# Routing order, zero rows and the last stage's additions rearranged in a cross-attention and mixture-of-experts kernel

**Trace summary.** The page is one execution under the profiler, slowest core; times in us unless marked ns, Lnnn a source line. Parts: engine busy times, 40 slices in busy tenths (PEclk is TensorE's granted clock), DMA queues, the critical chain, the costliest instruction groups (busy, mean ns, idle before and its releaser), DMA issues.

```text
span 945.2 us, 26594 instructions
## 1 busy us (share of the span) xinstructions
PE 606.5 (64%) x7097; PEld 492.4 (52%) x7097; DVE 749.0 (79%) x2245; ACT 569.6 (60%) x1468; POOL 588.0 (62%) x618
## 2 busy tenths in 40 slices
PE   3666665766566771103999999999999999600000
PEld 2555554555445661003887778788878788400000
DVE  7688888788888878631888888888888888569998
ACT  5876776877678773422777777777777777400000
POOL 3026777676766677860677777677777777733342
PEclk9855555555565555555999999999999999855555
DMA  9536565655555336994777777777777777399995
GB/s 268 147 93 202 196 189 174 201 186 180 185 175 174 108 120 201 309 285 120 214 226 226 228 223 226 209 227 221 227 229 225 215 226 223 121 356 355 345 340 207
DMA packets 137822, 202.76 MB, mean 215 GB/s; under 512 B 50576, under 2 KB 114064, under 8 KB 133584
## 3 DMA queue, kind: packets, MB, share of 16 engines
q1 hardware_dynamic: 106960, 119.24, 43.9%
q0 software_dynamic: 26112, 77.63, 22.1%
q10 hardware_dynamic: 4608, 4.20, 1.3%
HBM read 114.07 MB, written 86.93 MB: 213 GB/s over the span
## 4 chain that ended last, share of the span: by engine, by line
PE 37%; DVE 12%; issue 2%; DMA 1%; POOL 1%; ACT 1%; DVEq 0%; SPq 0%; ACTq 0%; POOLq 0%
PE gu_ps L1032 18%; PE y_ps L1053 9%; PE xT_ps L1021 6%; DVE yv L1174 4%; PE hT_ps L1043 3%; DVE xs L1181 3%; DVE yv L1177 2%; DVE ysum L1179 2%; DMA yl<-ytab 1%; POOL ytab L1191 0%; DVE yb L1154 0%; DVE hf L1139 0%; ACT hb L1091 0%; DVE xT L1121 0%; DMA ytab<-yb,ids 0%
## 5 line engine op out<-in xcount | busy, mean ns | idle before, releaser
L1191 POOL DMA_INDIRECT ytab<-yb,ids x288 | 278.8, 968 | 125.3 <-issue 79.4
L949 POOL DMA_INDIRECT xg<-xrow,slots x256 | 257.1, 1004 | 148.6 <-issue 71.9
L1032 PE MATMUL gu_ps<-wgu,xT 128*128 x1728 | 192.1, 248 | 7.2 <-DVE xT L1121 0.9
L1032 PEld LDWEIGHTS gu_ps<-wgu,xT 128*128 128x128 f16 x1728 | 128.9, 97 | 66.9 <-issue 44.6
L522 ACT ACTIVATE pr<-sc,nmax 128x64 f32<-128x64 f32 x512 | 125.3, 340 | 2.2 <-DVE nmax L646 2.1
L1021 PE MATMUL xT_ps<-identh,xt 128*128 128x128 f16 x1152 | 88.7, 220 | 57.9 <-DMA xt<-xg 57.9
L1053 PE MATMUL y_ps<-wdn,hT 96*128 x864 | 118.1, 272 | 0.1
L1091 ACT ACTIVATE hb<-hf,wfac 128x192 f16<-128x192 f32 x144 | 65.5, 455 | 67.7 <-DVE hf L1139 67.7
L1021 PEld LDWEIGHTS xT_ps<-identh,xt 128*128 128x128 f16 x1152 | 74.9, 99 | 58.7 <-DMA xt<-xg 58.7
L1078 ACT ACTIVATE xT<-xT_ps 128x512 f16<-128x512 f16 x144 | 85.9, 597 | 30.1 <-PE xT_ps L1021 27.0
L1154 DVE COPY yb<-y_ps 128x512 f32<-128x512 f32 x144 | 98.4, 684 | 0.8 <-PE y_ps L1053 0.8
(11 more groups left out here) (174 smaller groups left out, 1058.5 us busy)
## 6 DMA issues: line engine op xcount, KB each, us to landing
xt<-xg SPq DMA_DIRECT2D x288, 152.0 KB
yl<-ytab SPq DMA_DIRECT2D x32, 1024.0 KB, 7.3
cdup<-in_ctx_dram SPq DMA_DIRECT2D x64, 128.0 KB, 3.8
stage<-in_L_ffn_w_gate_dram SPq DMA_DIRECT2D x16, 384.0 KB, 3.8
stage<-in_L_ffn_w_up_dram SPq DMA_DIRECT2D x16, 384.0 KB, 3.7
stage<-in_L_ffn_w_down_dram SPq DMA_DIRECT2D x16, 384.0 KB, 5.0
xg<-zrow SPq DMA_DIRECT2D x33, 152.0 KB, 3.2
ytab<-yb,ids POOLq DMA_INDIRECT x288
```

The costliest lines, as they stand in the source:

```text
L949: nc.gpsimd.indirect_dma_start(xg, bass.IndirectOffsetOnAxis(ap=slots[b][:, j % 2, c:c + 1], axis=0), xrow[:, j % XR, :], None).then_inc(s ...
L1032: last = nc.tensor.matmul(gu_ps[b][:, t * GU:(t + 1) * GU], xT[b][:, t, src + half, :], wgu[:, part, half, bass.ds(at, GU)], start=(i == 0 ...
L1191: nc.gpsimd.indirect_dma_start(ytab_all, bass.IndirectOffsetOnAxis(ap=ids[q % RI][:, t:t + 1], axis=0), yb[r][:, t, :], None).then_inc(yb_ ...
```

**Starting point.**

| what | us |
|---|---|
| median of 3 runs | 948.98 |
| the profiled execution's own time | 947.05 |
| its span in the profile | 945.2 |
| GpSimd's first scatter to `xg` starts / its last ends | 62.4 / 422.4 |
| the last routing operation of VectorE ends | 371.4 |
| the last list is written | 383.9 |
| the middle stage's first matmul / the last stage's first load is issued | 439.4 / 828.0 |
| first and last yv addition of the last stage start | 832.9 / 940.7 |
| one scatter to `xg`, mean | 1.004 |
| one f32 transpose of 128 x 128 on TensorE, clock mostly at half (L384) | 0.431 |
| yv <- yl addition on VectorE in the last stage, mean behind 855 us (0.69 at the least) | 1.155 |

**Computes.**

```python
def reference(x, ctx, g_xattn, g_ffn, gate_w, w_gate, w_up, w_down):
    # x, ctx: (64, 64, 256) f32; 16 heads of 16; 32 experts, 8 per token, inner width 96
    x = x + tanh(g_xattn) * mha(layernorm(x), ctx, ctx)          # causal softmax, heads of 16
    h = layernorm(x).reshape(4096, 256)
    probs = softmax(h @ gate_w)
    w, sel = top_k(probs, 8);  w = w / w.sum(-1)
    # each expert takes at most C = 2048 of its (token, expert) pairs
    y = (silu(xg @ w_gate) * (xg @ w_up)) @ w_down               # per expert, on gathered rows xg
    return x + tanh(g_ffn) * scatter_add(w * y)                  # eight rows per token are added
```

**Modification.** The zero rows now lie in front of each expert's rows, at a fixed place, and are written during the loop (two experts a step from step 4); an expert's last row tile reads the 128 rows that end with its last row, so `part_id` counts down and `alive` marks the tile's last rows. In the loop, pair 0 is routed earlier, and for the other pairs the turning of the marks and the ranks moves behind the values and scores. The weight maxima go in twos at odd steps, four pieces are split in the loop and 20 behind it (eight and 16 before). Loads are put in another order. Two operations of each variance chain become one, as do two of `cum_run`. At the start of the middle stage `down` of the first two pairs comes a step earlier. In the last stage TensorE adds rows 0 to 3 of a token by products with an f32 identity, VectorE adds rows 4 to 7 and TensorE's sum, and GpSimd adds nothing.

```diff
+            MAX_OF = {5 + 2 * i: range(2 * i, 2 * i + 2) for i in range(3 * NWP // 2)}
+            MAX_LAST, SHARED_AFTER, SCALES_AT = 27, 25, NT + 1
+            SPLIT_OF = {NT + 1: range(0, 2), NT + 2: range(2, 4)}
+            SPLIT_LAST = range(4, 3 * NWP)
...
-                    sp.dma_start(zeros_to(slice(E * EROWS, E * EROWS + P)), zrow[:, :]).then_inc(spare_out, 16)
+                    zeroed = 0
                     for k in range(STEPS):
-                        natural(k + 3)
-                        doubled(k + 3)
-                        taken = len(range(0, max(0, min(k - MAX_AT, 3 * NWP)))) + sum(len(SPLIT_OF.get(i, ())) for i in range(k))
+                        natural(k + 5)
+                        if k:
+                            doubled(k + 3)
+                        for i in range(3, len(LOADS)):
+                            if k == 2 * i - 5:
+                                load_x(i)
+                        taken = sum(len(MAX_OF.get(i, ())) + len(SPLIT_OF.get(i, ())) for i in range(k))
                         while loaded < min(6 * NWP, taken + RINGW):
                             stage_load(sp, loaded)
                             loaded += 1
-
-                    sp.wait_ge(list_step, 1)
-                    for e in range(E):
-                        row = nc.sync.value_load(pad_list[0:1, e:e + 1], min_val=0, max_val=E * EROWS - P)
-                        sp.dma_start(zeros_to(bass.ds(row, P)), zrow[:, :]).then_inc(pads_out, 16)
-                        if loaded < 6 * NWP:
-                            stage_load(sp, loaded)
-                            loaded += 1
-                    sp.wait_ge(spare_out, 16)
-                    sp.wait_ge(pads_out, 16 * E)
+                        if k >= 4 and zeroed < E:
+                            for e in range(zeroed, min(E, zeroed + 2)):
+                                sp.dma_start(xg[e * EROWS:e * EROWS + P, :].rearrange("(a b) r -> a (b r)", a=ZROWS), zrow[:, :]
+                                             ).then_inc(zeros_out, 16)
+                            zeroed += 2
+                    while loaded < 6 * NWP:
+                        stage_load(sp, loaded)
+                        loaded += 1
+                    sp.wait_ge(zeros_out, 16 * E)
                     for b in range(XR):
                         sp.wait_ge(scat[b], 16 * TOP_K * len(range(b, NT, XR)))
...
                         g, late = GROUP_OF.get(k), GROUP_OF.get(k - 1)
+                        if late == 0:
+                            places(0)
                         if has(k - 1):
                             turn_exp(k - 1, 0)
                             turn_exp(k - 1, 1)
-                        if late is not None:
-                            turn_marks(late)
+                        if g == 0:
+                            turn_x(0)
                         if has(k - 1):
                             values(k - 1)
-                        if late is not None:
-                            places(late)
+                        if g == 0:
+                            gate(0)
                         if has(k + 1):
                             scores(k + 1)
-                        if g is not None:
+                        if g == 0:
+                            turn_marks(0)
+                        if late:
+                            turn_marks(late)
+                        if g:
                             turn_x(g)
                         if has(k + 2):
                             turn_qk(k + 2)
-                        if g is not None:
+                        if g:
                             gate(g)
+                        if late:
+                            places(late)
 
                     pe.wait_ge(weigh_step, WEIGH * NG)
-                    nc.tensor.matmul(n_ps, cum_run[:, :], onesb[:, 0:1], start=True, stop=True)
-                    nc.tensor.matmul(nrow_ps, onesb[:, 0:1], cum_run[:, :], start=True, stop=True).then_inc(n_done, 1)
+                    for t in range(2):
+                        last = nc.tensor.matmul(n_ps, cum_run[:, t, :], onesb[:, 0:1], start=(t == 0), stop=(t == 1))
...
                         g, late = GROUP_OF.get(k), GROUP_OF.get(k - 1)
+                        if late == 0:
+                            marks(0)
                         if has(k - 1):
                             turned_exp(k - 1, 0)
                             turned_exp(k - 1, 1)
-                        if late is not None:
-                            marks(late)
+                        if g == 0:
+                            features(0)
                         if has(k):
                             exps(k)
-                        if late is not None:
-                            gate_exps(late)
-                        if g is not None:
+                        if g:
                             features(g)
+                        if late:
+                            marks(late)
+                        if late == 0:
+                            gate_exps(0)
                         if has(k):
                             spread_values(k)
                         if has(k + 2):
                             queries(k + 2)
                             keys(k + 2)
+                        if late:
+                            gate_exps(late)
                         if g is not None:
                             high(2 * g)
                             high(2 * g + 1)
@@ -598,11 +617,12 @@
...
+                    nc.scalar.activation(warm[:, :], warm[:, :], ACT.Silu)
...
-                        nc.vector.tensor_tensor(cum_run[:, :], cum_run[:, :], mk[:, 0, :], ALU.add).then_inc(weigh_step, 1)
+                        nc.vector.tensor_tensor(cum_run[:, :, :], cum_run[:, :, :], mk[:, :, :], ALU.add).then_inc(weigh_step, 1)
+                        dve.wait_ge(weigh_step, base + 8)
+                        nc.vector.tensor_scalar(slots[b][:, :, :], slot8[:, :, :], -1.0, None, ALU.add).then_inc(routed, 1)
                         dve.wait_ge(weigh_step, base + 10)
-                        nc.vector.tensor_scalar(slots[b][:, :, :], slot8[:, :, :], -1.0, None, ALU.add).then_inc(routed, 1)
-                        nc.vector.tensor_tensor(cum_run[:, :], cum_run[:, :], mk[:, 1, :], ALU.add).then_inc(weigh_step, 1)
-                        dve.wait_ge(weigh_step, base + 11)
...
                         g, late = GROUP_OF.get(k), GROUP_OF.get(k - 1)
+                        if late == 0:
+                            weigh(0)
                         if has(k - 1):
                             attend(k - 1)
+                        if g == 0:
+                            pick(0)
+                        if k == 2:
+                            second_stats(0)
                         if has(k + 1):
                             mask_max(k + 1)
-                        if late is not None:
+                        if late:
                             weigh(late)
...
+                    nc.vector.tensor_copy(row_list[:, :], rows_ps).then_inc(lists_made, 1)
...
-                    nc.gpsimd.iota(iota_slot[:, :], [[EROWS, E]], base=1, channel_multiplier=0).then_inc(iotas_set, 1)
+                    nc.gpsimd.iota(iota_slot[:, :], [[EROWS, E]], base=P + 1, channel_multiplier=0).then_inc(iotas_set, 1)
...
-                    nc.gpsimd.iota(iota_p[:, :], [[0, 1]], base=0, channel_multiplier=1).then_inc(iotas_set, 1)
+                    nc.gpsimd.iota(iota_p[:, :], [[0, 1]], base=P - 1, channel_multiplier=-1).then_inc(iotas_set, 1)
...
-                            sp.wait_ge(sum_step, 3 * (t - RC) + 2)
+                            sp.wait_ge(sum_step, 2 * (t - RC) + 1)
+                            sp.wait_ge(half_made, t - RC + 1)
...
-                        if q + 1 < PAIRS:
+                        if q + 1 < PAIRS and q not in (1, 2):
                             turn_rows(q + 1)
                         if 0 <= q - 1 < PAIRS:
                             turn_hidden(q - 1)
-                        if 0 <= q - 2 < PAIRS:
+                        if q in (1, 2):
+                            turn_rows(q + 1)
+                        if 1 <= q <= 2:
+                            down(q - 1, e[q - 1])
+                        elif 2 <= q - 2 < PAIRS:
                             down(q - 2, e[q - 2])
+
+                    pe.wait_ge(ident_copied, 1)
+                    pe.wait_ge(y_done, PAIRS)
+                    for t in range(NT):
+                        pe.wait_ge(yl_in[t % RC], 16 * (t // RC + 1))
+                        wait(pe, half_read, t - 1)
+                        for r in range(4):
+                            last = nc.tensor.matmul(y_ps[t % 2][:, 0, :], ident32[:, :], yl[t % RC][:, r, :],
+                                                    start=(r == 0), stop=(r == 3))
+                        last.then_inc(half_made, 1)
 
                 @block.scalar
                 def _(act):
@@ -1164,7 +1209,9 @@
```

(117 more changed lines are left out.)

74 lines of the change are left out of this document (33 added, 41 removed).

**Estimate beforehand.** GpSimd's scatters were taken to bound the first stage, TensorE the middle, DMA the last. First stage 10 + 9 + 16 + 4 - 3 = 36 us, last 3: 948.98 - 36 - 3 = 910 us, range 896 to 929.

**After the run.** Faster: a run takes 3.2% less time than it did.

The changed kernel took 917.63 us (median of 4 runs, 916.01 to 919.94) beside 948.51 us for the kernel before: a ratio of 0.9681, 95% interval 0.965 to 0.9712. That is 30.9 us less; 910 us was forecast, with 896 to 929 as the range. The profiled execution took 916.01 us, its span is 914.2 us.

A forecast was written before the change was run, and what follows sets the result against it.

The forecast's parts named there:

- The last stage is bound by DMA, share 0.98; I give it 3 us: Last stage: DMA bounds it at 349 GB/s, 3.4 us a tile; 3 us saved from VectorE's lag behind the last load.
- TensorE hides: Last stage: four f32 products of 256 columns at half clock take 3.4 us, just the pace of the DMA.
- Of 21.0 us of starving, 16 come back: First stage: a pair of tiles takes 18.5 us, below GpSimd's 20.6 for its scatters, so 16 us of slot starving go.
- loose ends: First stage: SyncE's and the table load's loose ends, counted as 4 us saved.
- The first scatter 9 us sooner: First stage: routing the first pair earlier brings the first scatter from 62.4 to near 53 us, 9 us less.
- Removing the zeros' tail saves 10 us: End of first stage: zeros are written during the loop, so some 10 us behind the last scatter go.
- The middle stage stays: Middle stage, 439 to 828 us: bound by TensorE, its work and order unchanged but for two pairs; no gain or loss counted.
- two pairs: Middle stage: the only exception to its work and order staying; no time was counted for them.
- The weight split: First stage: 20 pieces behind the lists instead of 16, ending between 392 and 404 us; may take 3 us back.

**Why the prediction's total came out and its parts did not.**

**The cause.** The 30.9 us have two main sources. One is the last stage: with its additions put back alone (GpSimd adds, TensorE doesn't) the kernel took 934.7 us, 17.1 us more than the changed kernel's 917.6. (The stage itself lost more, 20.8 us by the traces of before and after; the kernel with it put back also lacks GpSimd's stop at its start, told below, and its first stage ended 2.6 us sooner.) The other is the order of routing in the first stage: with it alone put back the kernel took 929.4 us, 11.8 us more. By the traces 4.4 us come from the zero rows no longer ending the first stage, and the middle stage took 6.3 us back: with its first pairs in the old order the kernel took 911.3 us. These add up to 27.0 us, and 3.9 stay open. These kernels and the changed one were timed in three series, each with the kernel before beside it; by the differences of their ratios to that kernel the parts are 18.3, 12.3 and -5.8 us of 948.5, and with the 4.4 they make 29.2. So part of the rest lies in comparing one series with another; whether the parts also act together was not settled.

**"The last stage is bound by DMA, share 0.98; I give it 3 us": wrong, 20.8 us by the traces.** VectorE was the bound. Three signs stood in the trace of before: VectorE was busy 14.10 of 15 us, it waited for a load only once (13.1 us, ahead of the first tile), and the same DMA moved 408 GB/s in a stretch of 9 us early in that stage. VectorE's four operations filled 3.2 us of each tile. A fifth load buffer in the kernel before changed nothing (946.2 beside 947.1 us), so the number of loads in flight wasn't the bound. The DMA share was the trap: with VectorE slowed by needless additions in the changed kernel, it read 1.01 at 379 GB/s, where it reads 1.02 at 422 GB/s without them. Without VectorE in the way the loads went at 420 GB/s and a tile took 2.82 us, not 3.48.

**What GpSimd cost.** It took 1.3 us per tile on its own, and stretched one of VectorE's additions from 0.69 to 1.56 us. On average it made VectorE's first addition 1.16 us long instead of 0.69 and its last operation 0.91 instead of 0.48: 0.9 us a tile, more than the one addition of 0.69 us that it spared VectorE. The same four operations without GpSimd beside them would be 2.3 us, and with GpSimd's addition done by VectorE as well 3.0 us; both are estimates from these rows, and no run had VectorE add alone. The nearest is the changed kernel with two needless additions by VectorE, 3.1 us of its work a tile, which took 3.17 us a tile. A needless addition by GpSimd, put beside the changed last stage, doubled VectorE's first addition (0.69 to 1.34 us), while the DMA still moved 408 to 416 GB/s in four of five windows and 378 in the fifth. The Trainium skill, "SBUF — State Buffer", section "SBUF: two separate sides", says that an operation of VectorE with two SBUF inputs and one of GpSimd that reads SBUF take one port pair as a lock, and that whoever comes second waits in full. The trace agrees: beside a GpSimd addition of 1.44 us that began 0.42 us sooner, VectorE's ended 0.54 us behind GpSimd's. The same section of the Trainium skill says that compute doesn't slow a DMA; the 408 to 416 GB/s of those four windows agree.

**"TensorE hides": right, but for a reason it didn't use.** Four f32 products at half clock were to take 3.4 us, just the pace of the loads. They took 1.99 us at a granted clock of 1.00 (2.4 GHz); the window from 822 to 830 us shows 0.79, those behind it 0.89 to 1.00. In the first tile, ahead of that rise, at a clock of 0.54, 3.8 us passed from the first product to VectorE's addition that waited for the last. At the forecast 3.4 us TensorE would have paced the tiles near the old 3.48 us, and nearly all of this stage's gain would have been lost.

**"Of 21.0 us of starving, 16 come back": right, 18.6 did.** VectorE ended the routing at 351 us instead of 371, a pair of tiles each 19.1 us where it took 20.6, and GpSimd starved 2.4 us behind its first scatter. With the old order it starved 20.4 us again. The 4 us beside it, put down to loose ends, aren't there: GpSimd's scatters and the gaps between them took 333.3 us where they had taken 329.0, and its other waits 8.7 where 10.0, so 3 us were lost instead.

**"The first scatter 9 us sooner": wrong, it came 2.2 us later, at 64.6 us.** The first pair's marks were made by 50.8 us, but VectorE then waited 7.25 us for ScalarE's exponentials of the gate, which stand behind 3.9 us of attention exponentials in the next step. And GpSimd stood still for 7.9 us at the kernel's start in this profile, which delayed the first transposes by 1.3 us. Two kernels with the same first stage and without that stop had their first scatter at 62.0 and 62.3 us, beside 62.4 before: the earlier routing of the first pair gained next to nothing, and the stop goes with the 2 us lost. The order of one engine was read, not of all three.

**"Removing the zeros' tail saves 10 us": less than half of it.** Between the end of the last scatter and the first instruction of the next stage the changed kernel shows 8.18 us with no engine busy and, but for the last scatter's packets, no DMA, and five other kernels of its form show the same 8.18 us. Before, this time could pass beneath the zeros. From the last scatter's end to the middle stage's first transposes 17.0 us passed before and 12.6 us now, so 4.4 us were saved, not 10. With the zeros written behind the loop again the kernel took 918.9 us, not to be told from 917.6: under the new order they end ahead of the last scatter anyway. That the wait is GpSimd's own is the reading that fits all six; no run took it apart.

**"The middle stage stays": wrong by 7.6 us, by the traces.** Two pairs' down products moved one step forward make TensorE wait 4.0 us for ScalarE's copies, and in its first 20 us 130 matmuls are recorded, at granted clocks of 0.78 and 0.83, where 210 are, at 0.84 and 1.00, with the old order; at 117 in 10 us, the pace that follows, that is some 7 us. The forecast saw "two pairs" out of 144 and took them for nothing, but at the start of a pipeline they hold up all that follows. The stage took 385.8 to 388.2 us in all six kernels with the early products and 379.6 to 381.2 in the three without.

**The weight split** ended at 396.8 us, 12 us ahead of the last scatter, so the 3 us set aside for it weren't needed.

In sum: the first stage gave 17.8 us where 36 were forecast, the last 20.8 where 3 were, the middle one took 7.6 where 0 was. The forecast of 910 us came near 917.6 by luck: a miss of 18 us in the one stage met one of 18 us in the other.

**What to carry to other kernels.**

A DMA share near 1 doesn't say that the DMA is at its peak; here it read 0.98 at 349 GB/s, 1.01 at 379 and 1.02 at 422. Look for who sits idle between tiles, and compare the rate with the best stretch of the same stage. VectorE and GpSimd adding side by side from SBUF hardly split the work: here GpSimd spared VectorE 0.7 us a tile and cost it 0.9. An idle TensorE added four 128 x 256 f32 blocks by an identity in 2.0 us at a granted clock of 1.00, and VectorE's addition beside it stayed at 0.69 us. And a tail that is taken off the end of a stage saves only what stands out behind the other waits that end there; measure the handover first.

**What was not expected of the hardware.**

In the six kernels in which GpSimd has a copy to make at the start of the middle stage, 8.18 us passed from the end of its last indirect DMA to that copy, to the hundredth the same. In a seventh, with the last stage's additions put back, GpSimd has no copy to make there, and yet SyncE's first load of the middle stage came 9.1 us behind the last indirect DMA's end, just as in the changed kernel: the copy isn't the cause. At the kernel's start GpSimd stood still 7.9 us ahead of its first `affine_select` in the changed kernel, and to a like extent in the four others in which it has no `tensor_tensor` addition (that `affine_select` started at 9.1 to 10.9 us); in the four kernels with such an addition it started at 1.5 us. Nine profiles divide cleanly by that; why isn't shown. With the changed kernel's first stage the first scatter came at 62.0 and 62.3 us in the two kernels without the stop and at 64.6 to 66.5 us in the three with it.
